# Attention B of a two-attention, two-expert layer: queries and keys projected with the weights stationary, split and moved through memory instead of through TensorE

## The chip, the core and the metric

One core of a Trainium2 chip. The metric is the device time of one execution in microseconds. TensorE's clock has two levels, 1.2 and 2.4 GHz. The engines, each with its own instruction queue, are TensorE (PE; PEld is its weight load), VectorE (DVE), ScalarE (ACT), GpSimd (POOL) and SyncE (SP), which here only issues DMAs.

## The reference

4096 tokens (8 sequences of 512) of width 256 pass four blocks in turn: attention A, experts, attention B, experts. The change is in attention B:

```
qkv = layernorm(x) @ W_qkv + b_qkv        # 256 -> 3 x 256, 16 heads of 16
scores = q k^T / 4 + rel_bias[i - j + 256] # per head, 512 x 512 a sequence
out = softmax(scores) @ v
x = x + out @ W_out + b_out
```

Everything is fp32.

## The kernel before

Attention B (`build_attention_b`, names `ab_...` in the profile) goes over N = 32 tiles of 128 rows; four tiles (IB) are a sequence. Ahead of the first score a prologue prepares four tiles (AHEAD). Then each step i does the scores and softmax of tile i, prepares tile i + 4 and finishes tiles i - 2 and i - 3. Steps 0 to 7 (BODY = 8) are written out; a loop of three rounds does the other 24. The last four steps prepare tiles again that nobody reads (x is taken modulo N).

A step has 16 slots, one per head, on TensorE, VectorE and ScalarE, each a list in program order. In slot s:
- TensorE: the score matmul of head s (`scores`, L1297, into one of three banks; it waits until the bias three scores back is done), then the step's extra work of that slot, then in slots 3, 7, 11, 15 a group of value products (`values`, L1317), and last the four transposes of the exponentials of the head five back (`transpose_e`, L1305), into bank ET[0] for an even head and ET[1] for an odd one.
- VectorE: adds the table of relative bias to the score and takes the row maximum (`add_bias`, L1143); in odd slots it then copies ET[1] to SBUF (`copy_et`, L1153); then that slot's extra work.
- ScalarE: in odd slots it first copies ET[0] (`copy_et`, L1062); every fourth slot a copy of the value products (L1069); the exponential (L1053); then extra work.

TensorE's transposes in an even slot therefore wait for VectorE's copy of the odd slot before, and those in an odd slot for ScalarE's copy of two slots before.

The extra work stands in a table of slots:

```
PE_QK, PE_OUT, PE_XT, PE_WO, PE_OT, PE_V = 1, 3, 5, 6, 8, 10
PE_T = {10: 0, 12: 1, 13: 2, 15: 3}
PE_PV, ACT_O = 11, 12
ACT_OUT, ACT_XT = 2, 3
ACT_T = {9: 0, 12: 2, 14: 3}
DVE_STATS, DVE_QK, DVE_Y, DVE_O, DVE_V, DVE_T1 = 1, 3, 7, 8, 10, 13
```

OUT transposes the finished output (copied by ScalarE, L1074), WO is the output projection, Y adds the residual, XT transposes x (copied by ScalarE, L1041), OT transposes the heads' sums, O divides by them, V is the value projection. For q and k, `project_qk` (L1246) has x stationary and 512 weight columns moving, VectorE adds the bias (L1121), and GpSimd splits the result into a high and a low part (L979, L984), whose sum keeps fp32 accuracy in the faster fp32r matmuls. T: sixteen transposes (`transpose_parts`, L1282) in four groups bring the parts into the layout of heads; ScalarE (L1048) and VectorE (L1135) copy them out, k into k_T, q into q_T, and two DMAs a tile (`move_q`, L903) spread q into q_apart, in which the other head of a pair is zero.

SP's queue in a step: q of tile i + 1, x of tile i + 7, x again of tile i - 1 for the residual, y of tile i - 3. Ahead of the first score it carries the weights, x of seven tiles and eight loads of the bias table (`ab_toep`, L923).

Of the kernel before, what the change touches and what calls it, by code (L numbers as in the profile page):

```python
# [10 lines left out]
P = 128  # L11
# [721 lines left out]
def build_attention_b(nc, x_in, W_qkv, b_qkv_d, W_out, b_out, x_out, ext_d):  # L733

    N = TILES
    with ExitStack() as ctx:
# [17 lines left out]
        b_qkv = sb("b_qkv", [P, 3 * D])  # L754
# [28 lines left out]

        w_loaded = sem("w_loaded")
        toep_loaded = [sem(f"toep_loaded{q}") for q in range(4)]
        wq_scaled = sem("wq_scaled")
        ident_zeroed = sem("ident_zeroed")
        ident_ready = sem("ident_ready")
        v_cleared = sem("v_cleared")
# [10 lines left out]
        v_ps = sem("v_ps")  # L800
        qk_ready = sem("qk_ready")
        v_ready = sem("v_ready")
        hi_ready = sem("hi_ready")
        parts_ready = sem("parts_ready")
        t_ps = sem("t_ps")
        t_by_act = sem("t_by_act")
        t_by_dve = sem("t_by_dve")
# [23 lines left out]
        def run(eng, step):  # L831

            for k in range(BODY):
                step(k, k)
            with eng.Fori(1, N // BODY) as u:
                for k in range(BODY):
                    step(BODY * u + k, k)

# [50 lines left out]
        def _(sp):  # L889
# [28 lines left out]
            for j in range(3):  # L918
                load_x(j, j)
# [1582 lines left out]
```

## Time and profile before

| what | value |
|---|---|
| median of three runs | 2456.45 us (2453.25 to 2457.55) |
| profiled execution, own time | 2454.76 us |
| its span in the trace | 2453.0 us |
| granted TensorE clock, mean | 0.973 of full |
| TensorE busy | 2259.2 us, 92% |
| VectorE, ScalarE, GpSimd busy | 68%, 56%, 51% |
| Attention B, first DMA to last store | 1104.6 to about 1885 us |
| its first score | 1155.5 us |

Busy is the share of the span in which the engine runs an instruction. Matmul durations contain their pipeline, so starts of successive instructions tell more than their lengths.

### The profile page before, as it was taken

The page shows a single profiled execution, that of the slowest core. Times are in us where ns is not written, and L with a number is a line of the kernel's source. Part 1 is how long each engine was busy: PE and PEld are TensorE (multiplying, and loading weights), DVE is VectorE, ACT ScalarE, POOL GpSimd, SP SyncE. Part 2 cuts the span into 40 slices and gives each one's busy share as a digit, 9 for nine tenths or more (in the row PEclk, how much of TensorE's full clock was granted, in tenths as well). Part 3 has the DMA queues.
Part 4 walks back from the last instruction along what each step waited for, and adds up shares of the span by engine and source line. Part 5 has one row for each costly group of instructions (what it writes and reads, how often), then busy time and mean ns, then how long its engine had stood idle before and what let it go on. Part 6 is the DMA issues. An engine that isn't in the chain of part 4 may idle for free. (4 is left out here: it accounts for less than half of the span.)

```text
span 2453.0 us, 64065 instructions
## 1 busy us (share of the span) xinstructions
PE 2259.2 (92%) x17616; PEld 1767.4 (72%) x17617; DVE 1669.9 (68%) x4302; ACT 1361.5 (56%) x3087; POOL 1246.6 (51%) x1556
## 2 busy tenths in 40 slices
PE   7999999969999999975999999998997999999997
PEld 4444444439998888863777777777775999888886
DVE  7888888856764444434888887887885676444453
ACT  5888888855332222322777777777775533322232
POOL 5777777763345555655334432442443333555564
PEclk9999999979999999997999999999998999999999
DMA  4666666654544453335111111111112354444432
GB/s 124 173 172 172 172 170 171 171 159 134 152 156 127 101 129 77 54 45 180 38 47 41 43 47 43 36 47 43 42 41 74 134 160 159 117 101 103 103 54 44
DMA packets 231117, 254.88 MB, mean 104 GB/s; under 512 B 24498, under 2 KB 197042, under 8 KB 226802
## 3 DMA queue, kind: packets, MB, share of 16 engines
q1 hardware_dynamic: 198866, 196.15, 28.1%
q0 software_dynamic: 27264, 37.46, 9.4%
q10 hardware_dynamic: 4800, 18.88, 2.1%
q8 instruction: 105, 1.72, 0.3%
q14 instruction: 82, 0.67, 0.1%
HBM read 135.40 MB, written 82.67 MB: 89 GB/s over the span
## 5 line engine op out<-in xcount | busy, mean ns | idle before, releaser
L2382 PE MATMUL f_bank<-f_ring,f_late_r 128*128 x1704 | 458.1, 404 | 3.5 <-issue 3.5
L1143 DVE CUSTOM_DVE_ANT_0 ab_e_t<-ab_s,ab_toep 128x512 f32<-128x512 f32 x512 | 347.2, 689 | 128.8 <-PE ab_s L1297 127.6
L429 ACT ACTIVATE aa_e_t<-aa_s,aa_neg_max 128x512 f32<-128x512 f32 x512 | 350.5, 707 | 56.5 <-DVE aa_neg_max L506 55.9
L1053 ACT ACTIVATE ab_e_t<-ab_e_t,ab_neg_max 128x512 f32<-128x512 f32 x512 | 363.5, 721 | 23.2 <-DVE ab_neg_max L1143 23.2
L506 DVE TENSOR_REDUCE aa_neg_max<-aa_s 128x1 f32<-128x512 f32 x512 | 334.6, 683 | 34.3 <-PE aa_s L632 29.6
L2382 PEld LDWEIGHTS f_bank<-f_ring,f_late_r 128*128 128x128 f32 x1704 | 300.7, 189 | 60.1 <-issue 7.3
L1305 PE MATMUL ab_et<-ab_ident_r,ab_e_t 128*128 128x128 f32 x2048 | 318.6, 278 | 21.5 <-DVE ab_e_T L1153 19.1
L979 POOL TENSOR_SCALAR ab_parts<-ab_qk 128x512 fp32r<-128x512 f32 x68 | 100.7, 1498 | 445.4 <-DVE ab_qk L1121 445.4
L1305 PEld LDWEIGHTS ab_et<-ab_ident_r,ab_e_t 128*128 128x128 f32 x2048 | 230.8, 141 | 91.2 <-ACT ab_e_t L1053 41.7
L1918 ACT ACTIVATE f_gate<-f_bank 128x512 f32<-128x512 f32 x142 | 84.9, 598 | 355.9 <-PE f_bank L2382 355.9
L2203 DVE TENSOR_TENSOR f_hid_T_low<-f_bank,f_hid_T_high 128x512 fp32r<-128x512 f32 x142 | 98.2, 692 | 263.0 <-ACT f_hid_T_high L1929 263.0
L1297 PE MATMUL ab_s<-ab_k_T,ab_q_apart 128*128 128x512 f32 x512 | 247.1, 484 | 17.6 <-DMA ab_q_apart<-ab_q_T 8.9
L632 PE MATMUL aa_s<-aa_qk_T,aa_k_T 128*128 128x512 f32 x512 | 241.3, 513 | 15.4 <-ACT aa_e_t L429 14.7
L1062 ACT ACTIVATE ab_e_T<-ab_et 128x512 f32<-128x512 f32 x256 | 153.3, 599 | 138.0 <-PE ab_et L1305 138.0
L2292 PE MATMUL f_bank<-f_ring,f_shared_w 128*128 128x256 f32 x1536 | 212.4, 289 | 5.2 <-ACT f_gate L1876 3.1
L2292 PEld LDWEIGHTS f_bank<-f_ring,f_shared_w 128*128 128x128 f32 x1536 | 196.8, 194 | 6.8 <-ACT f_gate L1876 3.6
L1818 POOL DMA_INDIRECT f_late<-token_rows,f_idx_get x142 | 144.4, 1017 | 97.4 <-POOL f_idx_get L1816 97.4
L1153 DVE COPY ab_e_T<-ab_et 128x512 f32<-128x512 f32 x256 | 175.6, 686 | 2.5 <-PE ab_et L1305 2.5
L2404 PE MATMUL f_bank<-f_ring,f_hid_T_high 128*128 x1136 | 169.7, 292 | 1.5 <-ACT f_hid_T_high L1929 1.5
L1830 POOL DMA_INDIRECT out_x<-f_late,f_idx_add x71 | 114.0, 1605 | 101.6 <-DMA out_x<-f_late,f_idx_add 48.7
L1830 POOL DMA_INDIRECT after_f<-f_late,f_idx_add x71 | 113.3, 1595 | 101.0 <-DMA after_f<-f_late,f_idx_add 53.3
L632 PEld LDWEIGHTS aa_s<-aa_qk_T,aa_k_T 128*128 128x128 f32 x512 | 94.2, 189 | 82.9 <-ACT aa_e_t L429 61.1
(249 smaller groups left out, 4730.7 us busy)
## 6 DMA issues: line engine op xcount, KB each, us to landing
f_ring<-experts_up SPq DMA_DIRECT2D x10, 2048.0 KB, 8.2
aa_k_T<-aa_qk_T SPq DMA_DIRECT2D x132, 128.0 KB, 2.5
ab_q_apart<-ab_q_T SPq DMA_DIRECT2D x66, 256.0 KB, 3.8
experts_up<-aa_w_split SPq DMA_DIRECT2D x32, 512.0 KB, 3.4
f_ring<-experts_up ACTq DMA_DIRECT2D x6, 2048.0 KB, 8.1
f_ring<-experts_down SPq DMA_DIRECT2D x10, 1024.0 KB, 11.1
aa_w_raw<-in_L_ffn_We SPq DMA_DIRECT2D x33, 256.0 KB, 2.7
token_rows<-f_xn_all SPq DMA_DIRECT2D x16, 518.0 KB, 9.0
```

What stands on the lines that cost most here:

```text
L429: nc.scalar.activation(e_t[:, g, e, :], S[e][:], ACT.Exp, bias=shift, scale=-1.0, accum_out=den[:, g, e:e + 1]).then_inc(exp_done, 1)
L506: nc.vector.tensor_reduce(neg_max[:, 4 * (g % 2) + e:4 * (g % 2) + e + 1], S[e][:], AX.X, ALU.min)\
L632: nc.tensor.matmul(S[e][:], k_T[:, p, e, g * P:(g + 1) * P], qk_T[:, p, e, :, :].rearrange("p c r -> p (c r)"), start=True, stop=True).the ...
L1053: nc.scalar.activation(e_t[:, q, :], e_t[:, q, :], ACT.Exp, bias=neg_max[:, q:q + 1], scale=-1.0)\
L1143: nc.vector.tensor_tensor_reduce(out=e_t[:, s % 8, :], in0=S[(k * 16 + s) % 3][:], in1=toep[:, s, at:at + SEQ], scale=1.0, scalar=3.0e38, ...
L1153: nc.vector.tensor_copy(e_T[:, g % 2, s % 4, :, :], psum_heads(ET[1][:])).then_inc(et_by_dve, 1)
L1297: nc.tensor.matmul(S[(k * 16 + s) % 3][:], q_apart[:, k % 2, s, :], k_T[:, k // IB % 2, s // 2, :], start=True, stop=True).then_inc(s_done, 1)
L1305: last = nc.tensor.transpose(ET[s % 2][:, c * P:(c + 1) * P], e_t[:, s % 8, c * P:(c + 1) * P], ident[:])
L1830: pool.indirect_dma_start(out=x_out[:, :], in_=y_t[:, r, :], in_offset=None, compute_op=ALU.add, out_offset=bass.IndirectOffsetOnAxis(ap=i ...
L2292: last = nc.tensor.matmul(bank[:, 0:PAIR], shared_w[:, up_block(k, w_part, col + f * P)], xn_T(x_part, k, u), start=w_part + x_part + k == ...
L2382: last = nc.tensor.matmul(bank[:], x_T_parts[x_part][:, p, k, :], ring[:, slot, up_weights(k, w_part, col)], start=x_part + w_part + k == ...
L2404: last = nc.tensor.matmul(Y[p][:, 0:D], hid_T_parts[h_part][:, p, k * P:(k + 1) * P], ring[:, slot, down_weights(k, w_part)], start=h_part ...
```

## The change

Queries and keys are projected with chunks of 128 weight columns stationary and x moving, so that they come out transposed, [column, row]. The bias is then one value per partition. The parts are split from that (GpSimd in the steps, ScalarE and VectorE in the prologue), stored to a new tensor in memory (`queries_and_keys`) and loaded from there into k_T and q_apart in the layout of heads. `transpose_parts` and its copies are gone. The extra work has other slots, heads are taken in an order (`place`) that this layout gives, the tables of relative bias are loaded in two portions (512 of 896 columns first), all on SP's queue among x and the parts. The last eight steps are written out, and prepare no tiles beyond the last; the loop keeps 16 steps.

```diff
-        PE_QK, PE_OUT, PE_XT, PE_WO, PE_OT, PE_V = 1, 3, 5, 6, 8, 10
-        PE_T = {10: 0, 12: 1, 13: 2, 15: 3}
+        PE_QK, PE_OUT, PE_WO, PE_XT, PE_V, PE_OT = (1, 3), 4, 6, 8, 10, 12
         PE_PV, ACT_O = 11, 12
-        ACT_OUT, ACT_XT = 2, 3
-        ACT_T = {9: 0, 12: 2, 14: 3}
-        DVE_STATS, DVE_QK, DVE_Y, DVE_O, DVE_V, DVE_T1 = 1, 3, 7, 8, 10, 13
+        ACT_OUT, ACT_XT = 2, 6
+        DVE_STATS, DVE_QK, DVE_Y, DVE_V, DVE_O = 0, 4, 8, 12, 14
...
-            with eng.Fori(1, N // BODY) as u:
+            with eng.Fori(1, N // BODY - 1) as u:
                 for k in range(BODY):
                     step(BODY * u + k, k)
+            for k in range(BODY):
+                step(N - BODY + k, k)
...
+            def project_qk(j, k, m):
...
+                for n in range(m * KD, (m + 1) * KD):
+                    for c in range(KD):
+                        last = nc.tensor.matmul(chunk(QK(j), n), w_qkv[:, c, n * P:(n + 1) * P], xn_T[:, k % 2, c, :],
+                                                start=c == 0, stop=c == KD - 1)
...
+            def add_qk(j, k):
...
+                nc.vector.tensor_tensor(qk_T[:, k % 2, :, :], QK(j).rearrange("p (n t) -> p n t", t=P),
+                                        b_cols[:].unsqueeze(2).broadcast_to([P, 2 * KD, P]), ALU.add)\
+                    .then_inc(qk_ready, 1)
...
+            def split(j, k):
+                wait(pool, qk_ready, j + 1)
+                wait_apart(pool, hl_stored[k % 2], 4 * own(j, k) - 128)
+                nc.gpsimd.tensor_scalar(hl_T[:, k % 4, 0, :, :, :].rearrange("p m c t -> p (m c) t"),
+                                        qk_T[:, k % 2, :, :], 1.0, None, ALU.mult).then_inc(hi_ready, 1)
+                wait(pool, hi_ready, j + 1)
+                nc.gpsimd.tensor_tensor(hl_T[:, k % 4, 1, :, :, :].rearrange("p m c t -> p (m c) t"),
+                                        qk_T[:, k % 2, :, :],
+                                        hl_T[:, k % 4, 0, :, :, :].rearrange("p m c t -> p (m c) t").bitcast(F32),
+                                        ALU.subtract).then_inc(lo_ready, 1)
...
+            def store_parts(j, k):
+
+                wait(sp, hi_ready, j + 1)
+                wait(sp, lo_ready, j + 1)
+                for part in range(2):
+                    for half in range(2):
+                        sp.dma_start(hl_d[k % BODY, half, :, :, :, part, :].rearrange("n i d t -> (i d) n t"),
...
+            def load_k(j, k):
+
+                at = k % IB * P
+                wait_apart(sp, hl_stored[k % 2], 4 * own(j, k))
...
+                for half in range(2):
+                    rows = hl_d[k % BODY, half, KD:2 * KD, :, :, :, :].rearrange("c i d b t -> (d b) (c i) t")
+                    for a in range(2):
+                        lo = half * 64 + a * 32
+                        sp.dma_start(k_T[lo:lo + 32, k // IB % 2, :, at:at + P].bitcast(F32), rows)\
+                            .then_inc(k_moved[k % 2], 16)
+
+            def load_q(j, k):
+
                 wait_apart(sp, s_done, 16 * (j - 1))
...
+                for half in range(2):
+                    for a in range(2):
+                        rows = hl_d[k % BODY, half, 0:KD, :, :, a, :].rearrange("c i d t -> d (c i) t")
+                        for b in range(2):
+                            lo = half * 64 + a * 32 + b
...
+                if to_come(i, 1):
+                    load_q(i + 1, k + 1)
+                if to_come(i, AHEAD + 3):
+                    load_x(i + AHEAD + 3, k + AHEAD + 3)
+                if not has(i, 1):
+                    for h in range(0, HEADS, 2):
+                        load_tables(h, True)
+                if to_come(i, AHEAD):
+                    store_parts(i + AHEAD, k + AHEAD)
+                    load_k(i + AHEAD, k + AHEAD)
                 if has(i, 1):
                     load_xp(i - 1, k + BODY - 1)
```

TensorE's queue in slots 1 to 5 of step 7, before (a line with `x4` is four instructions; L1297 score, L1246 projection of q and k, L1330 OUT, L1317 values, L1236 XT, L1305 transposes of exponentials):

```order
L1297 MATMUL ab_s<-ab_k_T,ab_q_apart 128x512
L1246 MATMUL ab_m<-ab_w_qkv,ab_xn_T 128x512 x2
L1305 MATMUL ab_et<-ab_ident_r,ab_e_t 128x128 x4
L1297 MATMUL ab_s<-ab_k_T,ab_q_apart 128x512
L1305 MATMUL ab_et<-ab_ident_r,ab_e_t 128x128 x4
L1297 MATMUL ab_s<-ab_k_T,ab_q_apart 128x512
L1330 MATMUL ab_m<-ab_ident_r,ab_o_t 128x128 x2
L1317 MATMUL ab_o<-ab_e_T,ab_v_t 32x128 x16
L1305 MATMUL ab_et<-ab_ident_r,ab_e_t 128x128 x4
L1297 MATMUL ab_s<-ab_k_T,ab_q_apart 128x512
L1305 MATMUL ab_et<-ab_ident_r,ab_e_t 128x128 x4
```

The same slots of step 7 with the change (L1304 score, L1278 projection, L1324 values, L1337 OUT, L1312 transposes of exponentials):

```order
L1304 MATMUL ab_s<-ab_k_T,ab_q_apart 128x512
L1278 MATMUL ab_m<-ab_xn_T,ab_w_qkv 128x128 x4
L1312 MATMUL ab_et<-ab_ident_r,ab_e_t 128x128 x4
L1304 MATMUL ab_s<-ab_k_T,ab_q_apart 128x512
L1312 MATMUL ab_et<-ab_ident_r,ab_e_t 128x128 x4
L1304 MATMUL ab_s<-ab_k_T,ab_q_apart 128x512
L1278 MATMUL ab_m<-ab_xn_T,ab_w_qkv 128x128 x4
L1324 MATMUL ab_o<-ab_e_T,ab_v_t 32x128 x16
L1312 MATMUL ab_et<-ab_ident_r,ab_e_t 128x128 x4
L1304 MATMUL ab_s<-ab_k_T,ab_q_apart 128x512
L1337 MATMUL ab_m<-ab_ident_r,ab_o_t 128x128 x2
L1312 MATMUL ab_et<-ab_ident_r,ab_e_t 128x128 x4
```

The projection (each line's product is two records in the profile) is in two halves, the second in slot 3 beside the values, and OUT has gone to slot 4. In slots 12 to 14 the queue was:

```order
L1297 MATMUL ab_s<-ab_k_T,ab_q_apart 128x512
L1282 MATMUL ab_m<-ab_ident_r,ab_parts 128x128 x4
L1305 MATMUL ab_et<-ab_ident_r,ab_e_t 128x128 x4
L1297 MATMUL ab_s<-ab_k_T,ab_q_apart 128x512
L1282 MATMUL ab_m<-ab_ident_r,ab_parts 128x128 x4
L1305 MATMUL ab_et<-ab_ident_r,ab_e_t 128x128 x4
L1297 MATMUL ab_s<-ab_k_T,ab_q_apart 128x512
L1305 MATMUL ab_et<-ab_ident_r,ab_e_t 128x128 x4
```

and is now (L1331 is OT):

```order
L1304 MATMUL ab_s<-ab_k_T,ab_q_apart 128x512
L1331 MATMUL ab_m<-ab_ident_r,ab_o_sb 128x128 x4
L1312 MATMUL ab_et<-ab_ident_r,ab_e_t 128x128 x4
L1304 MATMUL ab_s<-ab_k_T,ab_q_apart 128x512
L1312 MATMUL ab_et<-ab_ident_r,ab_e_t 128x128 x4
L1304 MATMUL ab_s<-ab_k_T,ab_q_apart 128x512
L1312 MATMUL ab_et<-ab_ident_r,ab_e_t 128x128 x4
```

The parts' transposes are gone, and slots 13 and 14 carry nothing but scores and transposes of exponentials.

## Rows read from the trace of the kernel before

**Rows 1.** Busy time by stretch, attention B from first score: stretch, length, engines, clock

```profile
1155.50:1886.00 730.50, 691.13 (x7808) 553.92 (x7808) 590.36 (x1537) 553.16 (x1057) 262.94 (x261) 0.99 0.15 41
```

**Rows 2.** Waits from 1155 to 1864: total us, times, longest

```profile
PE ab_et L1305 <- DVE ab_e_T L1153: 19.1, 32, 0.6
```

**Rows 3.** Timeline of TensorE, one step of the loop, from slot 1: start, length

```profile
1799.70 0.48 PE L1297 MATMUL ab_s<-ab_k_T,ab_q_apart 128*128 128x512 f32 x1
...
1802.76 0.48 PE L1297 MATMUL ab_s<-ab_k_T,ab_q_apart 128*128 128x512 f32 x1
...
1804.82 0.48 PE L1297 MATMUL ab_s<-ab_k_T,ab_q_apart 128*128 128x512 f32 x1
...
1805.49 0.48 PE L1297 MATMUL ab_s<-ab_k_T,ab_q_apart 128*128 128x512 f32 x1
...
1807.99 0.48 PE L1297 MATMUL ab_s<-ab_k_T,ab_q_apart 128*128 128x512 f32 x1
...
1809.82 0.48 PE L1297 MATMUL ab_s<-ab_k_T,ab_q_apart 128*128 128x512 f32 x1
...
1810.93 0.48 PE L1297 MATMUL ab_s<-ab_k_T,ab_q_apart 128*128 128x512 f32 x1
...
1813.55 0.48 PE L1297 MATMUL ab_s<-ab_k_T,ab_q_apart 128*128 128x512 f32 x1
...
1816.36 0.48 PE L1297 MATMUL ab_s<-ab_k_T,ab_q_apart 128*128 128x512 f32 x1
...
1818.46 0.63 PE L1305 MATMUL ab_et<-ab_ident_r,ab_e_t 128*128 128x128 f32 x4 [0.64 <-DVE ab_e_T L1153]
1818.85 0.48 PE L1297 MATMUL ab_s<-ab_k_T,ab_q_apart 128*128 128x512 f32 x1
...
1821.65 0.48 PE L1297 MATMUL ab_s<-ab_k_T,ab_q_apart 128*128 128x512 f32 x1
```

**Rows 4.** Timeline of VectorE and GpSimd in the same step

```profile
1801.63 0.42 DVE L1113 BATCH_NORM_STATS2 ab_stats<-ab_x_t 128x6 f32<-128x256 f32 x1
1802.18 0.18 DVE L1116 BATCH_NORM_AGGREGATE ab_mean_var<-ab_stats 128x2 f32<-128x6 f32 x1
...
1805.56 2.96 POOL L979 TENSOR_SCALAR ab_parts<-ab_qk 128x512 fp32r<-128x512 f32 x2 [13.37 <-DVE ab_qk L1121]
...
1817.01 0.69 DVE L1143 CUSTOM_DVE_ANT_0 ab_e_t<-ab_s,ab_toep 128x512 f32<-128x512 f32 x1 [0.28 <-PE ab_s L1297]
...
1817.63 0.69 DVE L1153 COPY ab_e_T<-ab_et 128x512 f32<-128x512 f32 x1
```

**Rows 5.** Transposes of x and ScalarE's copy of them; ScalarE's copies in all

```profile
1805.81 0.38 PE L1236 MATMUL ab_m<-ab_ident_r,ab_xn 128*128 128x128 f32 x2
...
1806.23 0.38 ACT L1041 ACTIVATE ab_xn_T<-ab_m 128x256 f32<-128x256 f32 x1
1806.51 0.27 ACT L1069 ACTIVATE ab_o_sb<-ab_o 128x128 f32<-128x128 f32 x1
...
L1062 ACT ACTIVATE ab_e_T<-ab_et 128x512 f32<-128x512 f32 x256 | 153.3, 599 | 138.0 <-PE ab_et L1305 138.0
```

**Rows 6.** Timeline of TensorE, slots 13 and 15 of step 6, written out

```profile
1299.67 0.48 PE L1297 MATMUL ab_s<-ab_k_T,ab_q_apart 128*128 128x512 f32 x1
...
1302.02 0.48 PE L1297 MATMUL ab_s<-ab_k_T,ab_q_apart 128*128 128x512 f32 x1
```

**Rows 7.** Timeline before and after the first score, SP's issues among it

```profile
1115.45 0.44 SPq L923 DMA_DIRECT2D ab_toep<-bias_rows  x1
...
1155.52 1.19 PE L1297 MATMUL ab_s<-ab_k_T,ab_q_apart 128*128 128x512 f32 x2 [8.89 <-DMA ab_q_apart<-ab_q_T]
...
1173.59 1.27 SPq L903 DMA_DIRECT2D ab_q_apart<-ab_q_T  x2
```

**Rows 8.** DMA issues of attention A: count, size, us to landing; store, then load

```profile
after_a<-aa_y_t SPq DMA_DIRECT2D x29, 128.0 KB, 1.7
...
aa_v_p<-a_values SPq DMA_DIRECT2D x30, 128.0 KB, 2.1
```

More of the change, by code:

```diff
@@ L800, in build_attention_b @@
         v_ps = sem("v_ps")
+        v_ready = sem("v_ready")
         qk_ready = sem("qk_ready")
-        v_ready = sem("v_ready")
         hi_ready = sem("hi_ready")
[L804 to L807, printed above, removed]
+        lo_ready = sem("lo_ready")
+        hl_stored = [sem(f"hl_stored{p}") for p in range(2)]
+        k_moved = [sem(f"k_moved{p}") for p in range(2)]
         q_cleared = sem("q_cleared")
@@ new lines, in _ @@
+            sp.dma_start(b_v[:], b_qkv_d[2 * D:3 * D].partition_broadcast(P)).then_inc(wv_loaded, 16)
+            load_x(2, 2)
+            load_tables(0, False)
+            load_tables(2, False)
+            load_x(3, 3)
+            load_x(4, 4)
+            store_parts(0, 0)
+            load_x(5, 5)
+            store_parts(1, 1)
+            load_k(0, 0)
+            sp.wait_ge(q_cleared, 1)
+            load_q(0, 0)
+            load_x(6, 6)
+            store_parts(2, 2)
+            load_k(1, 1)
@@ L916, in _ @@
+            store_parts(3, 3)
+            load_k(2, 2)
+            load_k(3, 3)
+            for h in range(4, HEADS, 2):
+                load_tables(h, False)
             sp.dma_start(w_o[:], W_out.rearrange("(k p) n -> p k n", p=P)).then_inc(w_loaded, 16)
             sp.dma_start(b_o[:], b_out.partition_broadcast(P)).then_inc(w_loaded, 16)
-            for j in range(3):
-                load_x(j, j)
-            skewed = ext_d[:, P - 1:P - 1 + P * (EXT - 1)].rearrange("h (p w) -> p h w", w=EXT - 1)
@@ L1229, in transpose_x @@
                 if in_prologue(j):
-                    wait(pe, xn_T_ready, j)
-                elif isinstance(j, int) and j == AHEAD:
-                    wait(pe, t_by_act, 3 * j - 1)
-                else:
+                    wait(pe, xn_T_ready, j - 1)
+                elif not isinstance(j, int) or j > AHEAD:
                     wait(pe, qk_ready, j)
@@ L1291, in scores @@
                 if s == 0 and k % IB == 0:
-                    wait(pe, t_by_act, 3 * (i + IB))
-                    wait(pe, t_by_dve, i + IB)
+                    for p in range(2):
+                        wait(pe, k_moved[p], 32 * (i + IB))
                 if s == 0:
-                    wait(pe, q_moved[k % 2], 32 * (i // 2 + 1) if isinstance(i, int) else 16 * (i - k % 2) + 32)
-                nc.tensor.matmul(S[(k * 16 + s) % 3][:], q_apart[:, k % 2, s, :],
-                                 k_T[:, k // IB % 2, s // 2, :], start=True, stop=True).then_inc(s_done, 1)
+                    wait(pe, q_moved[k % 2], 8 * own(i, k))
+                nc.tensor.matmul(S[(k * 16 + s) % 3][:], q_apart[:, k % 2, place(s), :],
+                                 k_T[:, k // IB % 2, place(s) % 8, :], start=True, stop=True).then_inc(s_done, 1)
             def transpose_e(i, s):
@@ L1386, in _ @@
                 values(group, group)
-            wait(pe, t_by_act, 3 * (N + AHEAD))
             for j in (N - 2, N - 1):
```

284 lines of the change are left out of this document (115 added, 169 removed).

## The prediction

> **What bounds the kernel now.** I read the stretches by stage first. Attention B holds about 780 of the 2453 us, and from its first score to its end TensorE is busy 691 of 730 us [rows 1]; no other engine comes near. That makes it look like a TensorE bound, from which any cut of matmuls pays. The list of waits then shows one wait of TensorE, 32 times, once a tile, on VectorE's copy of transposed exponentials [rows 2]. Why once, and why there, the timeline of one step of the loop tells [rows 3, 4]; the argument hangs on it.
>
> A step has 16 slots. A plain slot (a score matmul, then four transposes of the exponentials five heads back) takes 0.67 us (1804.82 to 1805.49). What a slot carries besides comes on top: a group of value products 1.16 (slot 7, 1807.99 to 1809.82, less 0.67), the projection of queries and keys 1.72 (1799.70 to 1802.76 is 3.06, less two plain slots), transposes of two chunks 0.23 (slots 3 and 4: 2.73, less 1.34 and 1.16), of four 0.44 (slots 7 and 8: 2.94), four of the parts 0.31 (slots 11 and 12: 2.81). The output and value projections are half of 1.72 each, 0.86.
>
> VectorE copies every second head's transposes, in an odd slot, behind that slot's bias; the transposes of the even slot after it overwrite the bank. So a second length holds for each pair of an odd and an even slot: from the odd score 0.65 to its bias, 0.62 to the copy, 0.83 to the transposes (1816.36, 1817.01, 1817.63, 1818.46), 0.39 to the next odd score: 2.49 [rows 3, 4]. TensorE's own pair is two plain slots, 1.34, and its extras; with less than 1.15 of extras it waits. Today seven of eight pairs have about that or more, and only slots 13 and 14, with 0.31, wait. The pairs take 3.06, 2.73, 2.50, 2.94, 2.62, 2.81, 2.49, 2.80, in all 21.95. In the steps written out ahead of the loop, waits are answered faster: that pair takes 2.35 [rows 6], 0.14 less, and with about 0.1 less in slots 5 and 9 too I count 21.66 a step.
>
> **The change, part by part.** *Removed:* 16 transposes of parts, four slots with 0.31 each: 1.2 us of TensorE a tile; on ScalarE three copies, on VectorE one. *Projection:* 4 products of 512 columns become 16 of 128, in two lots of 8. At the same rate per column a lot is 0.86. No row shows this form; a single weight load takes 0.19 when nothing hides it, so a lot costs 0.86 to 1.52. I take 0.86, as every product here has its load under the one before. *Moved:* the lots stand in slots 1 and 3, transposes of the output in 4, of x in 8, of the heads' sums in 12; on VectorE statistics in 0, the bias of queries and keys in 4, the residual in 8, v in 12, the division in 14; ScalarE's copies of the two transposes stand in slots 2 and 6.
>
> By TensorE's work alone a step would be 10.7 plain, 3.4 for two lots, output and values, 4.6 for value products, 0.9 for transposes: 19.7. But each pair now has to be held against the copies:
> - Slots 1, 2 (one lot, 0.86): own 2.20. Slot 0's statistics take VectorE 0.73 (1801.63 to 1802.18 and 0.18): after 0.65 to its bias, 0.62 and 0.73, slot 1's bias can start at 2.00 instead of 0.67 + 0.65. It is 0.68 late on 2.49: 3.17 (+0.11).
> - Slots 3, 4 (lot, values, two transposes): 1.34 + 0.86 + 1.16 + 0.23 = 3.59 (+0.86).
> - Slots 5, 6 (output): own 2.20. VectorE comes from slot 4 at 0.65 + 0.62 + 0.60 (the new bias, paced like a copy) = 1.87 instead of 0.90 + 0.65: 0.32 late, 2.81 (+0.31). ScalarE binds nearly as much: its copy of the output's transposes stands ahead of slot 3's copy, but is transposed in slot 4 only. From score 4: 0.32, 0.42 to the copy, 0.28 to the next, 0.60 + 0.14 to the transposes in slot 5 [rows 5], 1.76 where TensorE needs 1.22; the pair is then 2.75.
> - Slots 7, 8 (values, x): 2.73 (-0.21). Slots 9, 10 (v, 0.86): the same wait of ScalarE behind slot 8, 2.75 (+0.13). Slots 11, 12 (values, heads' sums): 2.94 (+0.13). Slots 13, 14: nothing, 2.49 (0). Slots 15, 0: 2.50 (-0.30).
>
> In the loop a step is 1.03 longer, 22.98. Written out it is 0.88 longer, 22.54: there I take 0.13 off each answer and 0.1 off the statistics, so slots 1 and 2 take 2.92 (-0.14), while 9 and 10, bound by ScalarE alike, lose 0.22. First eight: 8 x 0.88 = +7.0 (step 0, with its slow start, counted like the others). Sixteen in the loop: 16 x 1.03 = +16.5. Four of the last eight change from 21.95 to 22.54, +2.4, less what steps 26 and 27 no longer prepare (statistics twice 0.57, x once 0.3): +0.9. The last four have no projection, v, x or statistics; TensorE's own work is 16.9, but the pairs are 2.35, 2.73, 2.75, 2.50, 2.66, 2.94, 2.35, 2.50 = 20.8 (slot 9: without x in slot 8 the residual makes VectorE 0.31 late), so -1.2 each where 5 us of work goes: -4.7. Steps: +19.7.
>
> *Round trip.* Queries and keys now go to memory and back: 4 stores, 4 loads of keys, 8 of queries a tile, where 2 moves were, all on SP's queue with x and y behind them. Issues cost 0.44 to 0.64 [rows 7], a trip 1.7 out and 2.1 back [rows 8]. GpSimd ends the low parts about 11.6 into the step: the bias starts at 7.9 (slot 4 at 6.6, then 0.65 and 0.62) and takes 0.7, then come two operations of at most 1.48 each (two in 2.96) [rows 4]. Stores are issued at 11.7 to 13.6 and landed by 16.5, keys issued by 18.7 and landed by 21 to 22.5. They are needed at 23, and by every fourth step only. The queries' 8 issues start with the step and end within 5 us. I cost it at 0: the rest of the step, slots 11 to 15, covers it with 0.5 to 2 us to spare.
>
> The Trainium skill (DMA: Bandwidth & Descriptors, on the anatomy of one DMA) gives each transfer about 2.0 us fixed, mostly the receipt of the write, longest to HBM. By that estimate out and back is 4.0 plus the data; the two rows give 3.8.
>
> *Before the first score.* Now the first queries are sent behind all tables, and the first score stands at 1155.52 [rows 7]. Afterwards the parts are split by ScalarE and VectorE, the tables' first part is 512 of 896 columns, and only two loads stand ahead of the parts. First stores at about 1121: today the first table is sent at 1115.45, once the first x is normalised, and the first projection starts then; projection, bias and split make 5 or 6 us more; from there SP issues 16 stores, 16 key and 8 query loads. At 0.44 to 0.64 each they end at 1139 to 1147, with 3 to 4 for landing: first score 1142 to 1151; I take 1147, -8.5. The tables' rest (3.1 MB), behind 3 MB more and the queries, is due a step later and should be there; it costs up to 4 if not.
>
> Sum: +19.7 - 8.5 = +11.2. On the profiled execution's own 2454.8 that is 2466.0; the median of the runs, 2456.45, stands 1.7 above it: 2468.
>
> **Rivals.**
> - *The copies are never late.* If VectorE's and ScalarE's extras fit in their idle time after all, the floors alone stay: 21.7 in the loop, 21.1 written out, 20.1 in the last four. Steps -18, in all -27: 2430, faster. For it: both have some 4 us of idle time a step. Against it: idle time lies behind the value products, not where slots 1, 5 and 9 need it, and slot 9 today shows 0.13 of such lateness. From 0.4 us a step less lateness than I count (11.2 over 28 steps) the change gains, from 0.6 measurably. If even the floors went, 19.7 a step: 2367.
> - *No difference.* The start gains 12 instead of 8.5, and the walk is 0.3 a step too high: 2456.
> - *The round trip is late.* Seven times a block of four tiles starts on keys just stored. If stores and loads land 2 us later than the bound, 7 x 2 = 14: 2482. For it: five dependent transfers in one queue, 512-byte rows.
> - *Weight loads show.* At 0.19 a product the lot in slot 3 costs 0.66 more in 28 tiles (slot 1's hides): +18.5, 2486. Against it: loads overlap today. The Trainium skill (TensorE: Matmul & The Clock Gate, on LDWEIGHTS) puts a load of 128 columns at 107 ns whatever its rows; by that estimate sixteen open loads would be 1.7 us a tile.
>
> **How the numbers follow.** A change under 0.2% (4.9 us) can't be told from none. Forecast 0.52, copies never late 0.15 (0.02 of it 2367), no difference 0.15, late trip 0.10, weight loads 0.08. Slower: 0.52, 0.10 and 0.08, less 0.02 for the forecast's low edge: 0.68; same 0.16; faster 0.16. The forecast's own range is 2457 to 2479 (start 4 either way, 0.25 a step); for 8 in 10 it reaches halfway to the faster rival and over both slower ones: 2444 to 2488.
>
> **What would show it.** In the loop a step near 23 us, with TensorE's transposes waiting on VectorE's copies in slots 2, 6 and 14 and on ScalarE's in 5 and 9, that line's idle time several times the present 19.1; projection records 107 ns apart; the last four steps near 20.8; the first score at 1142 to 1151. I am wrong if steps are under 22, if TensorE waits at slot 0 for moved keys, or VectorE at step 1 for tables.

## The result

The changed kernel takes 2468.8 us (median of 8 runs, 2465.0 to 2474.1), the kernel before 2454.0 on the same chip (8 runs, 2447.8 to 2461.1). The ratio is 1.0061, with a 95% interval of 1.0045 to 1.0077: slower, by about 15 us. The profiled execution, with 2474.05 of its own the slowest of the eight, has a span of 2472.2, 19.2 longer than the profiled one of before; where in the kernel the 4 us between these two differences lie is not known. What follows compares the two profiled executions.

The first view is the row of attention B by stretch, from its first score, that answers to [rows 1] (stretch, length, busy us of TensorE, weight loads, VectorE, ScalarE and GpSimd with their instructions, clock, DMA share, GB/s):

```profile
1151.30:1882.00 730.70, 645.54 (x7473) 527.35 (x7476) 557.46 (x1472) 496.04 (x945) 152.47 (x165) 0.99 0.33 88
```

Over the same 730 us TensorE has 46 us less to do, VectorE 33, ScalarE 57 and GpSimd 110, and the stage is still longer. What all four engines lost in work has become idle time. The list of waits from 1151 to 1881 says where (total us, times, longest), and answers to [rows 2]:

```profile
DVE ab_e_t L1178 <- PE ab_s L1304: 181.6, 236, 21.3
...
PE ab_et L1312 <- DVE ab_e_T L1188: 57.2, 69, 1.3
...
PE ab_s L1304 <- DMA ab_k_T<-queries_and_keys: 22.0, 1, 22.0
PE ab_et L1312 <- ACT ab_e_T L1099: 21.5, 56, 0.7
DVE ab_e_t L1178 <- DMA ab_toep<-bias_rows: 3.6, 1, 3.6
```

TensorE's wait on VectorE's copies is 57 us where it was 19, a wait on ScalarE's copies has come, and moved keys are waited for once only, before the first score. Step 10, in the loop, shows how (TensorE's scores of slots 0, 1, 2, 3, 4 and 5 and the two lots; it answers to [rows 3]):

```profile
1379.82 0.48 PE L1304 MATMUL ab_s<-ab_k_T,ab_q_apart 128*128 128x512 f32 x1
1380.49 0.48 PE L1304 MATMUL ab_s<-ab_k_T,ab_q_apart 128*128 128x512 f32 x1
1380.81 1.05 PE L1278 MATMUL ab_m<-ab_xn_T,ab_w_qkv 128*128 128x128 f32 x8
...
1382.05 0.48 PE L1304 MATMUL ab_s<-ab_k_T,ab_q_apart 128*128 128x512 f32 x1
...
1383.84 0.48 PE L1304 MATMUL ab_s<-ab_k_T,ab_q_apart 128*128 128x512 f32 x1
1384.15 1.05 PE L1278 MATMUL ab_m<-ab_xn_T,ab_w_qkv 128*128 128x128 f32 x8
...
1386.56 0.48 PE L1304 MATMUL ab_s<-ab_k_T,ab_q_apart 128*128 128x512 f32 x1
1387.45 0.47 PE L1304 MATMUL ab_s<-ab_k_T,ab_q_apart 128*128 128x512 f32 x1
```

VectorE in the same stretch (it answers to [rows 4]): the bias of slot 0, the statistics, the bias of slot 1, the copy:

```profile
1380.53 0.69 DVE L1178 CUSTOM_DVE_ANT_0 ab_e_t<-ab_s,ab_toep 128x512 f32<-128x512 f32 x1 [0.59 <-PE ab_s L1304]
...
1381.15 0.42 DVE L1145 BATCH_NORM_STATS2 ab_stats<-ab_x_t 128x6 f32<-128x256 f32 x1
1381.70 0.18 DVE L1148 BATCH_NORM_AGGREGATE ab_mean_var<-ab_stats 128x2 f32<-128x6 f32 x1
1382.00 0.69 DVE L1178 CUSTOM_DVE_ANT_0 ab_e_t<-ab_s,ab_toep 128x512 f32<-128x512 f32 x1
...
1382.62 0.69 DVE L1188 COPY ab_e_T<-ab_et 128x512 f32<-128x512 f32 x1
```

Slot 1's score is there at 1380.49 and its bias could start at 1381.14; the statistics hold it until 1382.00. The copy, and with it the transposes of slot 2 and slot 3's score, are late by as much: 3.35 for the pair, 1380.49 to 1383.84. The next pair, 1383.84 to 1387.45, is 3.61 of TensorE's own work: lot, values, two transposes.

By step, from one step's first score to the next one's, the difference to before adds up so: step 0 -0.2, step 1 +5.9, step 2 +1.1, steps 3 to 7 +4.5 (22.56 against 21.67), steps 8 to 23 +15.8, steps 24 to 27 -0.5, the last four -4.4. That is +22.3 from the first score to the last. Ahead of the first score the stage gained 4.9 (from its first DMA issue, 46.0 us instead of 50.9), behind the last score the kernel took 1.2 more, and the stage began 0.7 later: 19.2 of span, up to rounding. The first score, which answers to [rows 7], now waits for keys:

```profile
1151.30 1.19 PE L1304 MATMUL ab_s<-ab_k_T,ab_q_apart 128*128 128x512 f32 x2 [22.00 <-DMA ab_k_T<-queries_and_keys]
```

In steps 8 to 23 two things are mixed. A plain loop step takes 23.2 instead of 21.95. But the loop's jump back costs as well, in both kernels, and the one before jumps once more. The first score after the jump, in the kernel before at step 16 and in the changed one at step 16:

```profile
1505.84 0.50 PE L1297 MATMUL ab_s<-ab_k_T,ab_q_apart 128*128 128x512 f32 x1 [4.07 <-issue]
```

```profile
1522.56 0.79 PE L1304 MATMUL ab_s<-ab_k_T,ab_q_apart 128*128 128x512 f32 x1 [2.97 <-issue]
1523.15 1.05 PE L1312 MATMUL ab_et<-ab_ident_r,ab_e_t 128*128 128x128 f32 x4
```

"Issue" is a wait for nothing that the profile shows, on an engine that has just jumped. Behind it four transposes take 1.05 instead of 0.63: the granted clock from 1522.5 to 1526.5 is 0.50, the lower level (1.2 GHz), after TensorE stood still. Steps 15 and 16 together are 6.1 over two plain steps before, steps 23 and 24 again 6.1; with the change steps 15 and 16 are 5.3 over, and 23 and 24 nothing.

Step 1 has a wait of its own. VectorE's first bias of it, the one that uses the rest of the tables, stood here:

```profile
1174.30 0.69 DVE L1178 CUSTOM_DVE_ANT_0 ab_e_t<-ab_s,ab_toep 128x512 f32<-128x512 f32 x1 [3.57 <-DMA ab_toep<-bias_rows]
```

Behind this wait TensorE ran at the lower level for a while. The row of that stretch (columns as in the first view, the clock third from the end):

```profile
1177.00:1180.40 3.40, 3.40 (x21) 3.06 (x25) 1.71 (x5) 0.72 (x1) 0.00 (x0) 0.50 0.70 176
```

### The profile page after: what moved, and what is told of

Its sections match the earlier page's. It is cut to its first block and busy times, and to the rows that moved or that the text cites. A ratio compares the mean times of both kernels' runs of the same rounds, so it can differ in the third digit from the quotient of the medians.

```text
span 2472.2 us, 62613 instructions
## 1 busy us (share of the span) xinstructions
PE 2215.6 (90%) x17382; PEld 1744.0 (71%) x17383; DVE 1633.9 (66%) x4242; ACT 1305.5 (53%) x2978; POOL 1119.8 (45%) x1457
## 5 line engine op out<-in xcount | busy, mean ns | idle before, releaser
L1312 PE MATMUL ab_et<-ab_ident_r,ab_e_t 128*128 128x128 f32 x2048 | 320.8, 279 | 82.7 <-DVE ab_e_T L1188 57.4
L1312 PEld LDWEIGHTS ab_et<-ab_ident_r,ab_e_t 128*128 128x128 f32 x2048 | 230.0, 141 | 160.0 <-issue 88.7
L1304 PE MATMUL ab_s<-ab_k_T,ab_q_apart 128*128 128x512 f32 x512 | 247.0, 484 | 25.0 <-DMA ab_k_T<-queries_and_keys 22.0
L1035 POOL TENSOR_SCALAR ab_hl_T<-ab_qk_T 128x512 fp32r<-128x512 f32 x28 | 42.1, 1503 | 499.2 <-DVE ab_qk_T L1153 466.8
```

The source lines that it names most:

```text
L1304: nc.tensor.matmul(S[(k * 16 + s) % 3][:], q_apart[:, k % 2, place(s), :], k_T[:, k // IB % 2, place(s) % 8, :], start=True, stop=True).th ...
L1312: last = nc.tensor.transpose(ET[s % 2][:, c * P:(c + 1) * P], e_t[:, s % 8, c * P:(c + 1) * P], ident[:])
```

## The experiments

Each changes one thing of the changed kernel unless it says otherwise. Times are also given against the changed kernel's 1.0061, as the difference of the two ratios times 2454.

### Statistics out of slot 0

```diff
-        DVE_STATS, DVE_QK, DVE_Y, DVE_V, DVE_O = 0, 4, 8, 12, 14
+        DVE_STATS, DVE_QK, DVE_Y, DVE_V, DVE_O = 3, 4, 8, 12, 14
```

> The changed kernel with one number moved: VectorE's statistics of a later tile stand in slot 3 instead of slot 0, nothing else. Theory (VectorE is late): statistics in slot 0 push slot 1's bias back, and the pair of slots 1 and 2 falls from 3.35 to its copies' floor of 2.49 in the loop and from 2.87 to 2.35 written out; the pair of slots 3 and 4 has 3.6 us of TensorE's own work, which covers the statistics. 16 x 0.86 + 10 x 0.52 = 19 us less than the changed kernel, that is 2450, a little under the kernel before. Rival (the first lot of eight products itself makes the pair long, 1.34 + 0.86 and weight loads): the pair stays at 3.1 to 3.35, 2465 to 2469. Rival (any extra in a slot pays its length somewhere, also in slot 3): the pair of slots 3 and 4 grows by 0.7, 2465.

Measured: 2448.4, ratio 0.9986 (0.9977 to 0.9995), 18 us less than the changed kernel and 3 under the one before, a difference close to the noise. Slots 1 and 3 in step 11:

```profile
1391.55 0.48 PE L1304 MATMUL ab_s<-ab_k_T,ab_q_apart 128*128 128x512 f32 x1
...
1394.09 0.48 PE L1304 MATMUL ab_s<-ab_k_T,ab_q_apart 128*128 128x512 f32 x1
```

The pair is 2.54 with the same eight products in it, 2.35 written out, and slots 3 and 4 keep their 3.61 in which the statistics now lie. One number in a table, on an engine that is busy three quarters of the time, takes away all that the change cost.

### The second lot out of slot 3

```diff
-        PE_QK, PE_OUT, PE_WO, PE_XT, PE_V, PE_OT = (1, 3), 4, 6, 8, 10, 12
+        PE_QK, PE_OUT, PE_WO, PE_XT, PE_V, PE_OT = (1, 2), 4, 6, 8, 10, 12
```

> The changed kernel with the second lot of the projection's products in slot 2 instead of slot 3, where a group of value products stands as well. Theory (what counts is the pair: a lot in slots 1 and 2 hides under a pair that is long already, a lot in slots 3 and 4 comes on top of 1.16 for values): slots 3 and 4 fall from 3.61 to 2.75, slots 1 and 2 keep 3.35 in the loop and go from 2.87 to 3.06 written out: 16 x 0.86 + 12 x 0.67 = 22 us less, 2447. Rival (TensorE is the bound and a lot costs 0.86 wherever it stands): no change, 2469. Rival (weight loads show): then the lots' own records are over 110 ns apart and slots 1 and 2 exceed 3.4.

Measured: 2444.2, ratio 0.9969 (0.9957 to 0.9981), 23 us less. The scores of slots 1, 2, 3 and 5 of step 10, with both lots:

```profile
1371.49 0.48 PE L1304 MATMUL ab_s<-ab_k_T,ab_q_apart 128*128 128x512 f32 x1
1371.81 1.05 PE L1278 MATMUL ab_m<-ab_xn_T,ab_w_qkv 128*128 128x128 f32 x8
...
1373.05 0.48 PE L1304 MATMUL ab_s<-ab_k_T,ab_q_apart 128*128 128x512 f32 x1
1373.37 1.05 PE L1278 MATMUL ab_m<-ab_xn_T,ab_w_qkv 128*128 128x128 f32 x8
...
1374.84 0.48 PE L1304 MATMUL ab_s<-ab_k_T,ab_q_apart 128*128 128x512 f32 x1
...
1377.56 0.47 PE L1304 MATMUL ab_s<-ab_k_T,ab_q_apart 128*128 128x512 f32 x1
```

With both lots in slots 1 and 2 that pair stays at 3.35, since VectorE's statistics hold it anyway; slots 3 and 4 are down from 3.61 to 2.72. Written out, the first pair grows from 2.87 to 3.13, where 3.06 was expected. Slot 1 with its lot is 1.56, so a lot costs 0.89. Its eight products start 0.112 us apart: over the 0.110 that the rival of weight loads named, but by 0.02 us a lot only, and its other sign, a pair over 3.4, did not come. The Trainium skill (TensorE: Matmul & The Clock Gate, on LDWEIGHTS) puts a load of 128 columns at 107 ns; in this trace the loads lie under the product before, as eight products with a load each take 0.89 in all.

### x's copy out of slot 6

```diff
-        ACT_OUT, ACT_XT = 2, 6
+        ACT_OUT, ACT_XT = 2, 8
```

> The changed kernel with one number moved: ScalarE copies the transposes of x in slot 8, where TensorE makes them, instead of in slot 6. Theory (ScalarE's copy stands ahead of the transposes it needs and holds up the copy behind it): the pair of slots 9 and 10 falls from 2.71 to 2.49 in the loop and from 2.77 to 2.35 written out: 16 x 0.22 + 12 x 0.42 = 8.5 us less, 2460. Rival (VectorE sets that pair as it does the others): no change, 2469.

Measured: 2459.2, ratio 1.0031 (1.0019 to 1.0044), 7 us less. Slots 9 and 10 take 2.54 in the loop and 2.40 written out, where they took 2.71 and 2.77. In the changed kernel ScalarE stands idle for x's transposes with the copy of the exponentials behind it:

```profile
1392.88 0.39 ACT L1078 ACTIVATE ab_xn_T<-ab_m 128x256 f32<-128x256 f32 x1 [1.62 <-PE ab_m L1266]
1393.16 0.59 ACT L1099 ACTIVATE ab_e_T<-ab_et 128x512 f32<-128x512 f32 x1
```

### The keys' trip, made late

```diff
-        DVE_STATS, DVE_QK, DVE_Y, DVE_V, DVE_O = 0, 4, 8, 12, 14
+        DVE_STATS, DVE_QK, DVE_Y, DVE_V, DVE_O = 0, 7, 8, 12, 14
```

> The changed kernel with the bias of queries and keys in VectorE's slot 7 instead of slot 4, so that split, store and load of the keys start later; it measures the slack of the trip through memory. In the changed kernel the keys' loads are issued by 19.3 into a step of 23.2 and land 2.9 later, at 22.2. The bias moves by 3.9 us, from 7.9 to 11.8, and the landing to 26.1. Theory (the trip has about 1 us of slack, which is why it cost nothing): TensorE waits about 2.9 at the first score of a block of four tiles, seven times, 20 us more, 2489; in the other steps nothing changes but 0.1 to 0.3 between slots 5 and 9. Rival (more slack than that, since queues and landings overlap): no wait there, 2465 to 2472.

Measured: 2491.8, ratio 1.0164 (1.0150 to 1.0178), 25 us more. The keys' issue in step 11, which starts at 1411.88, and the first score of the next block:

```profile
1433.09 1.81 SPq L915 DMA_DIRECT2D ab_k_T<-queries_and_keys  x4
```

```profile
1437.85 0.50 PE L1304 MATMUL ab_s<-ab_k_T,ab_q_apart 128*128 128x512 f32 x1 [2.04 <-DMA ab_k_T<-queries_and_keys]
```

The keys land 26.0 into the step, where 26.1 was expected, and the pair of slots 15 and 0 is 4.81 instead of 2.51; it is 2.2 to 2.6 over at the other boundaries (one lies in the loop's jump). The rest of the 25 us is a longer pair of slots 7 and 8 (3.30 for 2.72): a plain loop step is 0.5 longer where 0.1 to 0.3 was expected. And behind three of the waits, in steps 4, 8 and 24, the granted clock is 0.50 for some 3 us, which makes step 4, for one, 1.0 longer than its neighbours. The pair of slots 5 and 6, from which VectorE's bias is gone here, still takes 2.78: that is what ScalarE's copy holds it to, beside the 2.86 with the bias. In the changed kernel the same issue, in step 15 that starts at 1496.14, is this row of SP's queue:

```profile
1513.63 1.80 SPq L915 DMA_DIRECT2D ab_k_T<-queries_and_keys  x4
```

It ends 19.3 into a step of 23.2; with the 2.9 that lie above between the end of the issue and the score, the trip was hidden there by about one microsecond.

### The rest of the tables, awaited in four parts

```diff
...
-                    if isinstance(i, int) and i == 1 and s == 0:
-                        dve.wait_ge(toep_rest, 8 * 16)
+                    if isinstance(i, int) and i == 1 and s % 4 == 0:
+                        dve.wait_ge(toep_rest[s // 4], 2 * 16)
```

> The changed kernel, in which step 1 waits for all eight parts of the tables' rest at its first slot; here slots 0, 4, 8 and 12 wait for the two parts of their own four heads. Theory (the wait of 3.57 us at the start of step 1 is what that step costs above the others): step 1 goes from 26.9 to about 23, 3.5 us less, 2465. Rival (the parts land in one go, or the first ones are as late as the last): no change, 2469.

Measured: 2462.1, ratio 1.0045 (1.0031 to 1.0059), 4 us less, with intervals that overlap; the trace is clearer: step 1 takes 22.56 instead of 26.90, and the granted clock in it is 1.00.

### The first keys on two queues

```diff
             store_parts(1, 1)
-            load_k(0, 0)
+            store_parts(2, 2)
+            load_x(6, 6)
+            store_parts(3, 3)
             sp.wait_ge(q_cleared, 1)
             load_q(0, 0)
...
+            first_keys(2)
+            first_keys(3)
```

(The last two lines stand in ScalarE's program and issue the keys' loads of tiles 2 and 3.)

> The changed kernel with the issues ahead of the first score ordered otherwise: the four tiles' stores first, then the first queries, and the keys' 16 loads split over two queues, tiles 0 and 1 on SP's, tiles 2 and 3 on ScalarE's, which has nothing to do then. In the changed kernel the parts of all four tiles are done at 1130.5, yet SP issues the last store at 1140.8 to 1143.4 and the last keys by 1147.5, at 0.53 to 0.66 each. Theory (the queue's issues set the first score, not the data): the last store is issued by 1133, the queries by 1138, SP's keys by 1142, ScalarE's by 1140, landing 2.9 later: first score at 1145 instead of 1151.3, 6 us less, 2463. Rival (the landings set it, two queues share the same engines): no change, 2469.

Measured: 2465.2, ratio 1.0053 (1.0039 to 1.0066), 2 us less, which the intervals do not tell from nothing, and the first score gained next to nothing. The issues came as planned, SP's last keys at 1141.8 and ScalarE's at 1139.0, yet the first score stands at 1149.20, 45.75 behind the first issue, where it was 46.0. The list of DMA issues from 1136 to 1150 (size, median us to landing), first of the changed kernel, then of this one:

```profile
ab_k_T<-queries_and_keys SPq DMA_DIRECT2D x12, 128.0 KB, 3.1
```

```profile
ab_toep<-bias_rows SPq DMA_DIRECT2D x6, 512.0 KB, 9.3
ab_k_T<-queries_and_keys SPq DMA_DIRECT2D x8, 128.0 KB, 6.9
ab_k_T<-queries_and_keys ACTq DMA_DIRECT2D x5, 128.0 KB, 5.2
```

What issuing gained, landing lost. 16 stores and 16 loads of 128 KB and 8 of 64 are 4.7 MB; in slices of 5 us from 1120 to 1145 the records show 149 to 208 GB/s, at which 4.7 MB take 23 to 32 us, and from the first store to the first score it is 29.4. In the first of these slices the stores still landed as soon as before, 2.5 us behind their issue, so the queue set the pace. From 1135 on the DMA engines themselves were full (busy share, next to last, over 1):

```profile
1140.00:1145.00 5.00, 0.00 (x0) 0.00 (x0) 0.00 (x0) 0.33 (x1) 0.00 (x0) 0.50 1.20 208
```

Step 1 gained 3.2 us (23.74 for 26.90) in this execution. The rest of the tables is issued 1.3 us sooner after the stage's first issue, VectorE waits 1.99 for it instead of 3.57, and the clock did not fall behind this shorter wait:

```profile
1168.84:1192.58 23.74, 19.15 (x234) 15.48 (x232) 16.88 (x44) 15.58 (x29) 4.82 (x5) 1.00 0.46 123
```

TensorE is busy 19.15 us in this step, and 20.73 in the same step of the changed kernel. So half of the 3.2 is the wait and half the clock. The length of a stand alone does not decide whether the clock falls: at the loop's jump it fell where TensorE had stood for 2.82 us (x's copy in slot 8) and not where it had stood for 2.83 (lots in slots 1 and 2).

### The kernel before with its last eight steps written out

```diff
-            with eng.Fori(1, N // BODY) as u:
+            with eng.Fori(1, N // BODY - 1) as u:
                 for k in range(BODY):
                     step(BODY * u + k, k)
+            for k in range(BODY):
+                step(N - BODY + k, k)
```

> The kernel before with nothing changed but its loop: two rounds of eight steps, and the last eight steps written out. Theory (each jump back to the loop's start costs some 6 us, 4.4 in the step that it ends and 1.6 in the next, and steps written out take 0.29 us less): one jump fewer, 6.1, and 8 x 0.29 = 2.3: 8.4 us less than before, 2444 to 2446. Rival (the jump's price is not saved, as code written out has to be fetched as well): 2.3 us less or no difference.

Measured: 2445.8, ratio 0.9976 (0.9965 to 0.9987), 6 us less than before. The last eight steps take 21.67 instead of 21.95, and there is one jump, dearer than either of the two:

```profile
1501.65 0.79 PE L1299 MATMUL ab_s<-ab_k_T,ab_q_apart 128*128 128x512 f32 x1 [5.60 <-issue]
```

Steps 15 and 16 are 8.9 over two plain ones. Over all profiles a jump costs 3.2 to 8.9 us. Two things add up to it: TensorE stands for 2.8 to 5.7 us, and the granted clock at its end and behind it is 0.50 for some 7 us in this run, some 3 in the kernel before, and it does not fall in two runs (lots in slots 1 and 2, and the spread kernel below), whose jumps cost 3.5 and 3.2. What sets the length of the stand is open. So of the change's parts this one alone is worth 6, and all the others together cost 21.

### The kernel before, packed

```diff
-        PE_QK, PE_OUT, PE_XT, PE_WO, PE_OT, PE_V = 1, 3, 5, 6, 8, 10
-        PE_T = {10: 0, 12: 1, 13: 2, 15: 3}
+        PE_QK, PE_OUT, PE_XT, PE_WO, PE_OT, PE_V = 1, 3, 5, 6, 8, 9
+        PE_T = {10: 0, 13: 1, 14: 2, 15: 3}
```

> The kernel before with its own work packed by the same rule: v's projection in slot 9 instead of 10, and the transposes of parts in slots 10, 13, 14 and 15 instead of 10, 12, 13 and 15 (ScalarE's copy of the third a slot later). Theory (a pair without value products has 1.15 us free): slots 11 and 12 fall from 2.81 to 2.50, slots 9 and 10 from 2.61 to 2.50, slots 13 and 14 carry two more transposes' 0.62 under their floor of 2.49: 32 x 0.4 = 13 us less, 2441. So the kernel before was not at its best either. Rival (a copy of parts becomes late, since two stand next to each other now): no gain or slower, 2454 or more.

Measured: 2446.5, ratio 0.9971 (0.9959 to 0.9982), 7 us less than before. Slots 11 and 12 fell to 2.51, slots 13 and 14 stayed at 2.49 with two groups of parts' transposes in them, 0.62 us, instead of one; slots 9 and 10 stayed at 2.61, which was expected wrongly. The edit leaves ScalarE's copy of the third group where it was, in slot 12, and not a slot later as the expectation has it. In every fourth step slot 15 takes 0.1 to 0.25 more.

### The table rewritten for the new work

```diff
-        PE_QK, PE_OUT, PE_WO, PE_XT, PE_V, PE_OT = (1, 3), 4, 6, 8, 10, 12
-        ACT_OUT, ACT_XT = 2, 6
-        DVE_STATS, DVE_QK, DVE_Y, DVE_V, DVE_O = 0, 4, 8, 12, 14
+        PE_QK, PE_OUT, PE_WO, PE_XT, PE_V, PE_OT = (1, 2), 3, 6, 5, 13, 9
+        ACT_OUT, ACT_XT = 2, 3
+        DVE_STATS, DVE_QK, DVE_Y, DVE_V, DVE_O = 1, 3, 7, 15, 11
```

> The changed kernel with its table of slots rewritten, the same work in every step: TensorE's lots in slots 1 and 2, the output's transposes in 3, x's in 5, the output projection in 6, the heads' sums in 9, v in 13; ScalarE's copies in 2 and 3; VectorE's statistics in 1, queries' and keys' bias in 3, residual in 7, division in 11, v's bias in 15. Theory (the change is slower only because its table leaves copies late and puts work where the pair is full): no pair is over its own work or its floor of 2.35 to 2.49; pairs then sum to 3.06 + 2.73 + 2.50 + 2.73 + 2.49 + 2.50 + 2.49 + 2.50 in the loop, some 21.0, and 20.5 written out, against 23.2 and 22.5: 16 x 2.2 + 8 x 2 + 4 x 1.2 = 56 us less, 2413, under both kernels. By a chain of starts that lets slots share their slack it is 20.6 and 20.3 and 2400. Rival (16 products of 128 columns and the trips through memory are dearer than what they replace, whatever the table): no better than the kernel before, 2454 or more.

Measured: 2400.1, ratio 0.9798 (0.9783 to 0.9812), 65 us less than the changed kernel. A step takes 20.84 in the loop and 20.50 written out: 3.12, 2.73, 2.49, 2.51, 2.49, 2.51, 2.49, 2.51. That is the 2400 of the chain of starts; the plain sum of pairs had given 2413. No instruction was taken out: the 15 us of the change, and 50 more, lay in the places of its operations. How far the kernel before would come with its own table rewritten as thoroughly was not tried; packing three of its slots gave it 7 us.

### Spread further

```diff
...
-                    if s in PE_QK and to_come(i, AHEAD):
-                        project_qk(m, k + AHEAD, PE_QK.index(s))
+                    if s == PE_QK[1] and to_come(i, AHEAD):
+                        if not has(i, 1):
+                            project_qk(m, k + AHEAD, 0)
+                        project_qk(m, k + AHEAD, 1)
+                    if s == PE_QK[0] and to_come(i, AHEAD + 1):
+                        project_qk(m + 1, k + AHEAD + 1, 0)
```

(with the slots that the expectation lists)

> The retimed kernel with its work spread further, and with the rest of the tables awaited in four parts. The first lot of the projection is made a step early, in slot 13, behind the division; the second in slot 1 with the output's transposes; the output projection and x's transposes share slot 5; the heads' sums and v share slot 9. ScalarE's copies stand in 2 and 5; on VectorE statistics in 1, bias in 3, residual in 7, division in 9, v's bias in 11. Theory (a pair costs the larger of its own work and the copies' floor, so extras of up to 1.15 are free in the four pairs without value products): pairs in the loop 2.49, 2.50, 2.49, 2.50, 2.64, 2.50, 2.49, 2.50 = 20.1 where the retimed one takes 20.84; written out 19.85 for 20.50; 20 us less by the sum, 13 if each step is as much above it as the chain of starts says, and 2 us less for the tables: 2378 to 2385. Rival (a lateness that the pairs don't show, as slot 9 now has 1.3 of work and the division behind it): 2390 to 2400. Rival (the keys' trip through memory, which lands some 19.7 into a step of 20.8, becomes late in the shorter step): a wait at the first score of each block of four tiles, and 2 to 3 us back in each of seven: 2395 to 2400.

Measured: 2386.3, ratio 0.9727 (0.9714 to 0.9740), at the upper end of what was expected. Written-out steps take 19.90 (2.45, 2.51, 2.42, 2.51, 2.64, 2.51, 2.35, 2.51) against 19.85 expected, loop steps 20.4 to 20.7 against 20.1, and no score waits for keys after the first. The loop's part is a lateness again: slots 1 and 3 take 2.55 and 2.68, as statistics in 1 and bias in 3 stand close.

### All 32 steps written out

```diff
...
-            with eng.Fori(1, N // BODY - 1) as u:
...
+            for i in range(N):
+                step(i, i % BODY)
```

> The spread kernel with tables in four parts, all 32 steps written out, no loop at all. Theory (a written-out step takes 19.9 where the loop's takes 20.4 to 20.7, since VectorE is answered faster when it waits on a constant, and the jump goes with the loop): 16 x 0.5 = 8 to 10 and 3 us for the jump: 12 us less than that kernel's 2386, 2374. Rival (more code has to be fetched, and that shows in stalls): no gain, 2386.

Measured: 2371.3, ratio 0.9672 (0.9659 to 0.9685), 13.5 us less. Every step from 7 to 26 takes 19.90. Its row by stretch, from the first score:

```profile
1148.20:1794.00 645.80, 631.64 (x7581) 531.79 (x7582) 569.11 (x1482) 501.92 (x954) 152.45 (x165) 1.00 0.38 100
```

Now TensorE is busy 632 of 646 us, and no stall like the jump's shows. Beside the changed kernel's row (646 of 731 busy) this is the idle time that was to be had.

### All of it together

The spread kernel, written out, and the first keys on two queues.

> All of it together: the spread table, the tables in four parts, 32 steps written out, and the first keys split over two queues. Theory (these gains lie in different stretches and add up): 6 us less than without the two queues, 2368, which is 86 us less than the kernel before. Rival (what starts sooner then waits in step 1 for tables that still come): the 6 us are lost there, 2374.

Measured: 2371.2, ratio 0.9669 (0.9656 to 0.9682): no gain over the one without the two queues, where 6 us were expected; it agrees with what the landings showed. Both beat the kernel before by 80 to 82 us.

## Why the prediction was right, and where it was not

The forecast was 2468, slower, by copies that come late; measured are 2468.8. The mechanism was the one named. That the number fits to a microsecond is luck. The forecast was a rise of 11.2 over the kernel before; the medians rose by 15, from a base that came out 2.4 lower in eight executions than in the three it was taken from, and the profiled executions by 19.3. Inside that, misses of both signs met: +4.6 in the loop's steps, +4.3 for the tables, +3.6 ahead of the first score, +1.9 outside the stretch from there to the last score, and -6.9 for a jump.

*Pairs.* Forecast for the loop 3.17, 3.59, 2.81, 2.73, 2.75, 2.94, 2.49, 2.50, measured 3.35, 3.61, 2.86, 2.72, 2.71, 2.94, 2.49, 2.51. Written out 22.54 forecast, 22.56 measured; in the last four 20.78 and 20.78. The experiments confirm three of the causes by taking each away alone: statistics, second lot, ScalarE's copy in slot 6. In slots 5 and 6 the two reasons given (2.81 by VectorE, 2.75 by ScalarE) stand as 2.86 and, with the bias moved, 2.78.

*The pair of slots 1 and 2 in the loop* was mis-sized by 0.18. The statistics cost VectorE 0.85 (1381.15 to 1382.00) and not 0.73, as between them and the next bias there is more than their durations, and slot 0's bias starts 0.71 behind its score and not 0.65. Together with slots 5 and 6 (2.86 for 2.81) and the rest it is 0.22 a step; steps 8, 14 and 22 have another 0.34 to 0.41 each, in slots 9 and 10 or 5 and 6, whose cause is open.

*The loop's jump was not in the prediction at all.* It was in the trace before, twice. Writing out the last eight steps took one away, 6.9 us by the steps, 6 by the experiment (with the quicker answers in it). The loop's sixteen steps, without the jumps, cost 21.1 instead of 16.5, and the jump that is gone gave that back and 2 more.

*Before the first score* I expected 8.5 us and got 4.9. Stores began at 1121.6 as foreseen, and the issues ended at 1147.5, at the late end of my 1139 to 1147; 3.5 for landing make 1151. The term that was mis-sized is the issue: the 40 of them, with two of x between, took 0.62 each, where 1147 for the first score rests on the middle of 0.44 to 0.64. I also priced only issues and the latency of a trip, and not the bytes, 4.7 MB at 150 to 210 GB/s. The experiment with two queues shows that sooner issues alone give nothing.

*The tables' rest* was costed at 0, with up to 4 if late. They were late: step 1 costs 5.9 more than before, of which 4.3 go when the wait is in four parts, 1.6 of them by the clock that fell behind the wait. VectorE's wait at step 1 was one of the signs by which the prediction would be wrong; it came, and what failed is this one term, which stood at 0. The first score, at 1151.3, is also just outside the 1142 to 1151 that were named.

*The trip through memory* cost nothing in the steps, and the slack was as reckoned: 0.5 to 2 us forecast, about 1 found, as 3.9 us of delay gave 2.0 to 2.6 us of waiting. The keys landed at 22.2 into the step, forecast was 21 to 22.5. A 128 KB store lands in 2.5 and a load in 2.9, where [rows 8] had given 1.7 and 2.1. The Trainium skill (DMA: Bandwidth & Descriptors, on the anatomy of one DMA) has about 2.0 fixed for each, and means there DMAs that GpSimd issues, where these are SP's; with 0.65 for 128 KB at 200 GB/s that is an estimate of 2.65, nearer to these than the rows of before were.

*Weight loads* show by at most 0.03 us a lot (0.89, forecast 0.86; products 112 ns apart, forecast 107).

Of the rivals, "copies never late" (2430) fell by the 57 us of waits on them, "late trip" by the single wait for keys, "weight loads" by the 0.89, and "no difference" by a start that gained less and steps that cost more than forecast, where it needed the reverse. The two sums: forecast +19.7 for the steps and -8.5 for the start, measured +22.3 and -4.9, the former with -6.9 of jumps and +4.3 of tables in it that no step of mine had.

## What to carry to other kernels

When several engines pass a ring of buffers round, price a moved or added piece of work by the interval between two hand-overs in which it stands: work below that interval's slack is free, work beside other work costs its full length, and a short job on the second engine just ahead of the hand-over costs as much as one on the first. A change of operations and the table that places them are two changes; before judging the operations, place them anew, which here was worth 65 us, where the change as made cost 15. With a further spread, the tables awaited in four parts and the loop written out it was 95. And read the trace for what the loop itself costs before it is unrolled or rolled.

## What the runs showed of the hardware

- A jump back to the loop's start stopped TensorE for 2.8 to 5.7 us with nothing waited for, and in all but two profiles the granted clock was 0.50 for some 3 to 7 us behind it: 3.2 to 8.9 us a jump. Thirty-two steps written out cost nothing of the kind.
- The granted clock also fell to 0.50 for some 3 us behind VectorE's wait of 3.6 us for tables, in which TensorE stood for 3.5 (1.6 us more of TensorE's time in that step), and behind three of TensorE's six waits of 2.0 to 2.3 us for keys. Length alone does not decide it: of two stands of 2.8 us at the jump one was followed by it and one not.
- The same step takes 19.90 written out and 20.4 to 20.7 in the loop (21.67 and 21.95 in the kernel before), the shortest pair 2.35 and 2.49. In the loop the waits compare with a register, written out with a constant; that this is the cause was not tried apart.
- Loads of 128 KB that land in 3.1 us when one queue issues them took 5.2 and 6.9 when two queues did, with the DMA engines' busy share at 1.03 to 1.20 and 196 to 208 GB/s: sooner issues gained nothing there.
